# Projecting two of four channel tiles from unnormalised fp32, with the normalisation folded into weights and bias

### Which function is being tuned?

```python
x = x + L0_conv(_gn(x))                    # 7x7, depthwise, filters computed from the image
x = x + L1_conv(_gn(x))

def L1_conv(xf):                           # xf: (b, 512, 4096)
    A  = einsum('mc,bcn->bmn', WA, xf) + bA            # m = 128
    Bm = softmax(einsum('mc,bcn->bmn', WB, xf) + bB, axis=1)
    Vm = softmax(einsum('mc,bcn->bmn', WV, xf) + bV, axis=1)
    gd = einsum('bmn,bkn->bmk', A, Bm)
    Z  = einsum('bmk,bkn->bmn', gd, Vm)
    return einsum('cm,bmn->bcn', WR, Z) + bR
```

### Which lines change?

Tiles 0 and 1 (SPLIT = 2) keep their high and low halves, now in natural pixel order, and all of them are made by GpSimd and ScalarE. Tiles 2 and 3 have none: the sum of X and the convolution is written in fp32 into N, where their halves were, and `mix` multiplies that fp32 directly, with one fp32 matmul a tile, by fp32 weights that VectorE has scaled by the tile's NRM (`fold`). A product of the means with the scaled weights (`bias`) is taken off the bias of the projection (B1x). The last tile's add now waits for all low halves, since their ring of normalised pieces lies in the place of tile 3. The diff, cut to its core:

```diff
-AHEAD = 3
+SPLIT = 2
+LOWS = SPLIT * CHUNKS
+XN_RING = 2
...
+        x1 = [X[:, t, :] for t in range(SPLIT)] + [
+            N[:, t * PHASED:(t + 1) * PHASED].bitcast(F32) for t in range(SPLIT, CT)]
...
 GpSimd, image():
-                for m in range(SHARED):
-                    normalize(i, m + 1)
+                for m in range(LOWS):
+                    if m + 1 < LOWS:
+                        normalize(i, m + 1)
...
                     low(i, m)
-                before_add = (CT - 2) * CHUNKS + LOWS_EARLY + NR
-                for m in range(SHARED + 1, before_add):
-                    normalize(i, m)
+                pool.wait_ge(lo_ready, (i + 1) * LOWS)
+                apart(pool)
                 add_last_tile(i)
-                for m in range(before_add, (CT - 1) * CHUNKS + NR):
-                    normalize(i, m)
 
                 for nt in range(NT):
-                    if nt < CHUNKS - NR:
-                        normalize(i, (CT - 1) * CHUNKS + NR + nt)
...
 ScalarE, image():
                 root(CT - 2, 1)
                 fetch_y(CT - 1, PPT - 2, PPT, range(GC // 2))
-                for m in range(2 * CHUNKS, (CT - 1) * CHUNKS):
-                    high(i, m)
                 root(CT - 1, 1)
-                for m in range((CT - 1) * CHUNKS, (CT - 1) * CHUNKS + AHEAD):
-                    high(i, m)
...
-                    act.activation(bass.AP(YN, (q + SV // 2) % SV * W, [[HW, P], [1, SH], [SV * W, AV], [SH, AH]]),
-                                   bank[5 + q % 2][:, :].rearrange("p (v a b) -> p v a b", v=SH, b=AH),
-                                   ACT.Copy).then_inc(v_read, 1)
+                    act.activation(YN[:, q * CHUNK:(q + 1) * CHUNK], bank[5 + q % 2][:, :], ACT.Copy).then_inc(v_read, 1)
...
 VectorE, image():
+                def fold(t):
+
+                    v.tensor_scalar(MEANS[:, :], ONE[:, :], gm[:, t:t + 1], None, ALU.mult).then_inc(w1_folded, 1)
+                    v.tensor_scalar(W1r[:, t - SPLIT, :], W1r[:, t - SPLIT, :], NRM[:, 0, t:t + 1], W_SCALE, ALU.mult,
+                                    ALU.mult).then_inc(w1_folded, 1)
+
                 spread_in(CT - 2, 1, 1.0)
-                for m in range(SHARED, SHARED + LOWS_MEANWHILE):
-                    low(i, m)
                 variance(CT - 2, 1, 1.0)
-                for m in range(SHARED + LOWS_MEANWHILE, SHARED + 2 * LOWS_MEANWHILE):
-                    low(i, m)
                 scale_out(CT - 2, 1)
-                for m in range(SHARED + 2 * LOWS_MEANWHILE, (CT - 2) * CHUNKS + LOWS_EARLY):
-                    low(i, m)
+                fold(CT - 2)
 
                 y_whole(CT - 1)
+                v.wait_ge(lo_ready, (i + 1) * LOWS)
                 add(CT - 1, range(SH - 1))
                 measure_x1(CT - 1, range(8))
...
-                norm(CT - 1, 1, lows_meanwhile)
-                for m in range((CT - 1) * CHUNKS, (CT - 1) * CHUNKS + AHEAD):
-                    low(i, m)
+                norm(CT - 1, 1)
+                v.wait_ge(bias_done, i * SPLIT + 1)
+                fold(CT - 1)
+                v.wait_ge(bias_done, (i + 1) * SPLIT)
+                ch.after(v.scalar_tensor_tensor(out=B1x[:, :], in0=bank[4][:, 0:QKV], scalar=-1.0 / W_SCALE, in1=B1[:, :],
+                                                op0=ALU.mult, op1=ALU.add))
...
-                    if nt < CHUNKS - AHEAD:
-                        low(i, (CT - 1) * CHUNKS + AHEAD + nt)
...
 TensorE, image():
+                    o = bank[qkv_bank(nt)][:, 0:QKV]
                     for t in tiles:
-                        for lo, wt in ((0, W1h), (0, W1l), (1, W1h)):
-                            mm = pe.matmul(bank[qkv_bank(nt)][:, 0:QKV], pixels(1, t, nt, lo), wt[:, t, :],
-                                           start=(t == 0 and lo == 0 and wt is W1h), stop=(t == CT - 1 and lo == 1))
+                        if t >= SPLIT:
+                            mm = pe.matmul(o, x1[t][:, nt * P:(nt + 1) * P], W1r[:, t - SPLIT, :], start=False, stop=(t == CT - 1))
+                        else:
+                            for lo, wt in ((0, W1h), (0, W1l), (1, W1h)):
+                                mm = pe.matmul(o, pixels(1, t, nt, lo), wt[:, t, :],
+                                               start=(t == 0 and lo == 0 and wt is W1h), stop=False)
                     return mm
 
+                def bias(t):
+
+                    pe.wait_ge(w1_folded, (i * SPLIT + t - SPLIT + 1) * 2)
+                    pe.matmul(bank[4][:, 0:QKV], MEANS[:, :], W1r[:, t - SPLIT, :], start=(t == SPLIT),
+                              stop=(t == CT - 1)).then_inc(bias_done, 1)
...
                 for nt in range(PREFILL):
-                    mix(nt, range(CT - 2))
+                    mix(nt, range(SPLIT))
+                bias(CT - 2)
+                for nt in range(PREFILL):
+                    mix(nt, range(SPLIT, CT - 1))
                 average(GM, CT - 1, 1)
-                pe.wait_ge(lo_ready, i * 32 + (CT - 2) * CHUNKS + early_phases)
-                for nt in range(PREFILL):
-                    mix(nt, range(CT - 2, CT - 1))
+                bias(CT - 1)
```

More of the change, by code:

```diff
@@ L96 @@
 SPREAD_TAPS_AT = {4: 2, 10: 3}
-SHARED, LOWS_MEANWHILE, LOWS_EARLY = CHUNKS + 2, 2, 3
-assert LOWS_EARLY + 3 * LOWS_MEANWHILE >= CHUNKS and SHARED + 2 * LOWS_MEANWHILE <= (CT - 2) * CHUNKS
 X_MEAN_AT = 28
@@ L175, in conv_attention_program @@
         W1 = N[:, CT * PHASED:CT * PHASED + 2 * CT * QKV]
-        W1h, W1l = (W1[:, k * CT * QKV:(k + 1) * CT * QKV].rearrange("p (t o) -> p t o", t=CT) for k in range(2))
+        W1h, W1l = (W1[:, k * SPLIT * QKV:(k + 1) * SPLIT * QKV].rearrange("p (t o) -> p t o", t=SPLIT) for k in range(2))
+        W1r = W1[:, 2 * SPLIT * QKV:].bitcast(F32).rearrange("p (t o) -> p t o", t=CT - SPLIT)
+        assert SPLIT == CT - SPLIT
         WR = N[:, CT * PHASED + 2 * CT * QKV:CT * PHASED + 2 * CT * QKV + 2 * C].bitcast(F32)
         assert CT * PHASED + 2 * CT * QKV + 2 * C <= CT * NROW
[L180 to L184, removed]
+        x1 = [X[:, t, :] for t in range(SPLIT)] + [
+            N[:, t * PHASED:(t + 1) * PHASED].bitcast(F32) for t in range(SPLIT, CT)]
+        assert PHASED == 2 * HW
+        S_AT, S_RING = 2 * PHASED, 2
+        T1_AT = (CT - 1) * PHASED
+        XN1_AT = T1_AT + PACK * TOEP
+        assert S_RING * SREC <= PHASED and XN1_AT + XN_RING * 2 * CHUNK <= CT * PHASED
+        W1f = N[:, XN1_AT:XN1_AT + 2 * SPLIT * QKV].bitcast(F32).rearrange("p (t k) -> p t k", t=SPLIT)
+        assert 2 * SPLIT * QKV <= XN_RING * 2 * CHUNK
         XS = sb("XS", [P, XS_SIZE], F16)
@@ L226, in conv_attention_program @@
               arena[:, tail:tail + 2 * CHUNK].bitcast(F32), arena[:, tail + 2 * CHUNK:tail + 4 * CHUNK].bitcast(F32)]
-        XN1 = [N[:, CT * PHASED - (r + 1) * 2 * CHUNK:CT * PHASED - r * 2 * CHUNK].bitcast(F32) for r in range(NR)]
+        XN1 = [N[:, XN1_AT + r * 2 * CHUNK:XN1_AT + (r + 1) * 2 * CHUNK].bitcast(F32) for r in range(XN_RING)]
         xs_used = X_RING * PACK * XROW
@@ L244, in conv_attention_program @@
         ONE = sb("ONE", [P, P], F32)
+        B1x = sb("B1x", [P, QKV], F32)
         GSEL, QM, SCM = sb("GSEL", [P, P], F32), sb("QM", [P, P // GC], F32), sb("SCM", [P, C // GC], F32)
@@ L257, in conv_attention_program @@
         SCR = F0[:, :, :].rearrange("p t k -> p (t k)")[:, 0:C // GC]
+        MEANS = F0[:, :, :].rearrange("p t k -> p (t k)")[:, 0:P]
         SC, RSC = sb("SC", [P, CT], F32), sb("RSC", [P, CT], F32)
@@ L292, in conv_attention_program @@
         stats_in = sem("stats_in")
+        w1_folded, bias_done = sem("w1_folded"), sem("bias_done")
         var_ready, root_ready = sem("var_ready"), sem("root_ready")
@@ L380, in phased, with by_tile, piece, cells @@
                            [[CT * NROW, P], [XROW if layer == 0 else 2 * PIX, SH], [1, PIX]])
[L382 to L389, removed]
+        def by_tile(v):
+            return v.rearrange("p (q n) -> p q n", n=PIX)
+        def piece(t, k):
+            return X[:, t, k * CHUNK:(k + 1) * CHUNK]
         def residual(t, c):
-            return (bass.AP(X, t * HW + c, [[CT * HW, P], [W, SV], [SV * W, AV], [SH, AH]]),
+            def cells(v):
+                return v.rearrange("p (a v j h) -> p h v a j", v=SV, j=AH, h=SH)[:, c, :, :, :]
+            return (cells(x1[t]), cells(X[:, t, :]),
                     bass.AP(YN, c * PIX, [[HW, P], [SH * PIX, SV], [AH, AV], [1, AH]]))
         def slot(m):
-            return (XN1 if m < (CT - 1) * CHUNKS else XN)[m % NR]
+            return XN1[m % XN_RING]
         def pixels(layer, t, nt, lo):
@@ L570, in image @@
                     if k == PPT + 7:
-                        sp.dma_start(W1f, w1T).then_inc(w1_in, 16)
+                        sp.dma_start(W1f, w1T[:, 0:SPLIT, :]).then_inc(w1_in, 16)
+                        sp.dma_start(W1r, w1T[:, SPLIT:CT, :]).then_inc(w1_in, 16)
                         sp.dma_start(WR, WRT).then_inc(w1_in, 16)
```

(123 more changed lines are left out.)

### Where does the old version spend its time?

The page is one execution under the profiler, slowest core; times in us unless marked ns, Lnnn a source line. Parts: engine busy times, 40 slices in busy tenths (PEclk is TensorE's granted clock), DMA queues, the critical chain, the costliest instruction groups (busy, mean ns, idle before and its releaser), DMA issues.

```text
span 909.1 us, 19767 instructions; the slowest of 8 cores (891.8 to 909.1 us)
## 1 busy us (share of the span) xinstructions
PE 627.7 (69%) x8044; PEld 522.2 (57%) x8044; DVE 625.1 (69%) x1047; ACT 387.2 (43%) x825; POOL 332.4 (37%) x253
## 2 busy tenths in 40 slices
PE   0233765778868962399987576598785875179988
PEld 0233765778868961266643376598685874146643
DVE  4767664545869797769868755454879797774457
ACT  1874530211232445376588743122222355186530
POOL 2657550003025548432266405000307355552210
PEclk9956886988988986689989988699998997579999
DMA  8735316989793932886049993699895854000017
GB/s 277 267 142 188 125 41 170 232 196 195 178 249 95 239 89 64 337 264 234 1 124 314 329 312 122 181 239 263 208 232 146 196 128 115 0 1 1 1 73 297
DMA packets 133626, 155.96 MB, mean 172 GB/s; under 512 B 42912, under 2 KB 108960, under 8 KB 127904
## 3 DMA queue, kind: packets, MB, share of 16 engines
q1 hardware_dynamic: 90176, 121.42, 44.4%
q10 hardware_dynamic: 43360, 33.28, 15.2%
HBM read 83.37 MB, written 71.30 MB: 170 GB/s over the span
## 4 chain that ended last, share of the span: by engine, by line
PE 37%; DVE 24%; DMA 17%; ACT 9%; issue 5%; POOL 3%; ACTq 3%; SPq 2%; DVEq 0%; POOLq 0%
PE bank L1600 13%; PE bank L1626 12%; DVE TW L1290 5%; DMA YN<-convolved 4%; PE bank L1672 4%; DMA XS<-normalized 3%; DVE N L1290 3%; DVE X L1301 3%; DMA convolved<-YS 3%; PE bank L1525 3%; ACT N L845 3%; DVE ST L1131 3%; DVE N L1091 2%; DMA out<-RAW 2%; PE bank L1544 2%
## 5 line engine op out<-in xcount | busy, mean ns | idle before, releaser
L1600 PE MATMUL bank<-XS,TW 128*128 128x120 f16 (+1 forms) x2304 | 159.7, 240 | 77.1 <-DVE TW L1290 48.5
L1600 PEld LDWEIGHTS bank<-XS,TW 128*128 128x128 f16 x2304 | 154.9, 109 | 80.6 <-issue 50.3
L933 ACT ACTIVATE YS<-bank,SCM 128x128 f32<-128x128 f32 x256 | 72.9, 367 | 246.8 <-PE bank L1600 203.4
L1600 PE MATMUL bank<-XS,N 128*128 128x120 f16 (+1 forms) x2304 | 138.9, 223 | 12.1 <-DVE N L1290 8.0
L1626 PE MATMUL bank<-N 128*128 128x384 f16 x768 | 144.2, 342 | 3.5 <-DVE N L1100 2.9
L1600 PEld LDWEIGHTS bank<-XS,N 128*128 128x128 f16 x2304 | 134.8, 100 | 13.3 <-issue 11.4
L694 POOL TENSOR_TENSOR X<-X,YN 128x1024 f32<-128x1024 f32 x10 | 38.9, 3906 | 232.1 <-DMA YN<-convolved 232.1
L1626 PEld LDWEIGHTS bank<-N 128*128 128x128 f16 x768 | 78.3, 102 | 53.2 <-issue 9.9
L1290 DVE COPY TW<-RAW 32x1536 f16<-32x1536 f16 x88 | 60.8, 691 | 56.5 <-PE bank L1600 41.5
L822 ACT ACTIVATE N<-X,NRM 128x512 f16<-128x512 f32 x64 | 80.8, 1305 | 34.2 <-DMA convolved<-YS 13.6
L1131 DVE BATCH_NORM_STATS2 ST<-X 128x6 f32<-128x512 f32 x128 | 80.2, 679 | 13.6 <-POOL X L694 8.0
(11 more groups left out here) (144 smaller groups left out, 1081.0 us busy)
## 6 DMA issues: line engine op xcount, KB each, us to landing
XS<-normalized SPq DMA_DIRECT2D x64, 288.0 KB, 5.4
X<-x SPq DMA_DIRECT2D x16, 1024.0 KB, 17.7
convolved<-YS ACTq DMA_DIRECT2D x64, 256.0 KB, 5.4
YN<-convolved ACTq DMA_DIRECT2D x56, 256.0 KB
RAW<-filters SPq DMA_DIRECT2D x160, 60.0 KB, 4.7
normalized<-N SPq DMA_DIRECT2D x4, 2304.0 KB, 8.4
normalized<-N SPq DMA_DIRECT2D x8, 1152.0 KB, 17.6
layer<-X SPq DMA_DIRECT2D x4, 2048.0 KB, 15.8
```

What stands on the lines that cost most here:

```text
L933: act.activation(YS[:, s, at], bank[k % B_RING][:, at], ACT.Copy, scale=SCM[:, n:n + 1]).then_inc(ys_ready, 1)
L1600: mm = pe.matmul(o, lhs, rhs, start=(n == 0 and wl == 0 and xl == 0), stop=(n == len(blocks) - 1 and wl == 1))
```

### How long did it take before?

| what | before |
|---|---|
| time, median of 3 runs (lowest to highest) | 911.84 us (909.63 to 915.09) |
| the profiled execution: its own time / span on its slowest core | 911.23 / 909.1 us |
| PE busy | 627.7 us (69%) |
| DVE busy | 625.1 us (69%) |
| ACT busy | 387.2 us (43%) |
| POOL busy | 332.4 us (37%) |
| mean of one GpSimd normalisation of a piece (L659) | 1581 ns |
| mean of one GpSimd low half (L681) | 1640 ns |
| mean of one ScalarE high half (L822) | 1305 ns |

### Faster or slower?

New time over old: 0.9898, so faster.

The kernel after the change takes 903.46 us (median of 4 runs, 901.55 to 905.73), the kernel before in the same comparison 913.29 us. The ratio is 0.9898, with a 95% interval of 0.9857 to 0.994. The profiled execution after took 903.65 us, with a span of 901.9 us on its slowest core, where before it was 909.1 us.

The account below looks back on a forecast made before the run. The prediction took the projection, where the change acts, to be bound by TensorE. From 912 us it took off 28 for the stretch before, added 17 for longer blocks and took off 1: 900 us, range 888 to 913.

Parts of the forecast that it names:

- The blocks lose 17 us: Projection's full blocks: two fp32 matmuls replace six fp16 ones, 2.60 us a block, 17 us lost over 27 blocks and two images.
- The stretch before wins 14 us an image: Between the last convolution pack and the full blocks: removing halves of tiles 2 and 3 wins about 14 us an image, 28 in all.
- The adds start 3 us earlier, the measurement 7, the scale 9: After the last convolution pack: adds should start 3 us earlier, the measurement 7, the scale about 9, without lows between steps.
- The middle term: Measurement after the last tile's add, which had waited 3.99 us for GpSimd: should start 7 us earlier.
- From the scale to the first full block it takes 8 us instead of 11: Before the full blocks: folding, bias product and five single fp32 matmuls take some 8 us instead of 11.
- Without the gap TensorE is at full clock when the full blocks begin, worth 2 us: At the first full block: without the gap TensorE should be at full clock, winning another 2 us an image.
- GpSimd's lows end about when the rows land: Before the last add: GpSimd's sixteen normalised pieces and lows should end near 770 us, about when the last convolved rows land.
- the way to a slower kernel: Last add waits for all GpSimd's lows; ending only at 778 us, they leave about 918 us; slower was given 0.17.
- Simpler patterns and a smaller weight split give 1 or 2 us: Access patterns and weight split: simpler patterns and halving the split may give 1 or 2 us more.

### Why was the prediction right?

The forecast was 900 us, 12 less than before; measured are 903.46 us, 9.8 less than the 913.29 of the kernel before in the same comparison. The main cause of the measured outcome is that the folded tiles need no high and low halves between the last convolved rows and the first projected block. That stretch became some 27 to 28 us shorter over the two images, and 17 us of it were paid back in longer blocks. Two runs show it: with the old access patterns put back and only the fold kept, the kernel took 900.86 us, which can't be told from the change's time; and with the two fp32 products of each full block replaced by six fp16 matmuls, everything else kept, it took 878.34 us.

- *The blocks lose 17 us.* Forecast was 2.60 us a block instead of 2.28; the pitch is 2.59. From the first to the last bias add the change takes 74.3 and 73.8 us, and with fp16 products in the full blocks 65.8 and 65.6: 16.7 us over two images. VectorE's measuring of the next image beside image 0's blocks hid none of it. An fp32 product of 384 columns takes 1.29/2 = 0.65 us, an fp16 one 1.95/12 = 0.16. The Trainium skill, page "FP8 and Floating Point Precision", section "TensorE Precision Notes", states that true fp32 takes four passes through the array; the trace agrees, with a ratio of 4.0.
- *The stretch before wins 14 us an image.* In images 0 and 1, by the median of the eight cores, it won 5.3 and 5.1 us from the last eviction to the measurement of tile 3, and 4.5 and 4.5 from there to the first bias add. In the first blocks, where high and low halves of tile 3 had stood between the bias adds, it won 69.6 - 65.8 = 3.8 and 3.6, which the run with fp16 blocks shows without the longer products. That makes 13.6 and 13.2, and 0.5 in image 0 from the simpler copy of V.
- *The adds start 3 us earlier, the measurement 7, the scale 9.* Counted from the start of the last eviction on the slowest core of each (753.91 us after, 758.85 before), the adds start at 12.1 us instead of 15.4, the measurement at 20.5 instead of 25.4, and the scale is out at 29.5 instead of 37.8: 3.2, 4.9 and 8.3 us. The middle term was the most mis-sized. VectorE's three adds now start with GpSimd's and take 8.32 us instead of 6.03. The steps from the measurement to the scale, with no lows between them, won 3.4 us, where the forecast has 2. That these two errors partly offset each other is luck.
- *From the scale to the first full block it takes 8 us instead of 11.* On the core shown it is 791.56 - 783.45 = 8.1 us, and before 808.02 - 796.65 = 11.4. The term held.
- *Without the gap TensorE is at full clock when the full blocks begin, worth 2 us.* Before, TensorE stood still for 5.31 us just ahead of the first full block, and its granted clock was 0.50 from 808 to 812 us. After, the single products lead into that block without a pause, and the clock was 1.00 from 791 to 794 us. What the lower clock cost is the delay from the first full block to the second beyond the steady pitch: 2.1 us on the core shown, but only 1.2 and 1.3 on the median of the eight cores, and nothing after. So the mechanism is right and the term a little too large. The five single products themselves still ran mostly at the lower clock, 0.50 from 784 to 787 us, and took 5.68 us; five of 0.65 us, as in the full blocks, would be 3.2.
- *GpSimd's lows end about when the rows land.* The estimate of 770 us, by the old durations, is 11.2 us after the start of the last eviction. They ended 7.8 us after it, at 761.67 us, 4.4 us ahead of the adds. GpSimd ran beside a VectorE that measured or stood idle, and its last normalisations took 0.77 us each, where the mean before was 1.58. The error cost nothing, and the way to a slower kernel, that the last add waits for the lows, was further off than was thought: even with the slower patterns the lows ended 4.4 us ahead of the adds.
- *Simpler patterns and a smaller weight split give 1 or 2 us.* This is not shown. Only the 0.5 us of the copy of V in image 0 can be read from the parts; no run varied the weight split, and by their times the kernel with the old patterns and the whole change (0.9913 and 0.9898 of the kernel before) can't be told apart.

What the prediction did not see is that these simpler patterns, which it valued at 1 or 2 us, could have brought as much alone. With nothing folded and only the pixel order changed, the kernel took 895.53 us: its stretch is 9.9 us shorter than before, where the whole change has 10.9 left after its longer blocks, and its own blocks keep their 2.28 us. Beside the fold, which takes half of the pieces off the path, the patterns are worth little.

### What carries over to other kernels?

Where a change makes a step longer to make its preparation shorter, count both from the rows of their own stretch: here some 27 us against 17, and the busiest engine became busier while the kernel became faster. Two remedies for one stretch don't add up: with the fold alone the kernel's stretch is 9.9 us shorter, with the pixel order alone 9.9, with both 10.9; so price the cheap one first, and by itself, before the one that costs something elsewhere. A layout that is changed only because another change needs it can be worth as much as that change.

### What did the runs show of the hardware?

**A step of four fp32 values costs VectorE and ScalarE over half more time, GpSimd a fifth.** The same 512 elements of a piece are read contiguously or in steps of four fp32 values. The view of one line gives the shortest, median and longest duration in ns. On VectorE and ScalarE the steps are those of the kernel before:

```profile
L1100 DVE TENSOR_TENSOR N<-N x28: 1034/1060/1439, 340.1 to 794.7; 128x512 f16<-128x512 f32 x28
```

```profile
L822 ACT ACTIVATE N<-X,NRM x64: 1271/1297/1368, 267.2 to 812.3; 128x512 f16<-128x512 f32 x64
```

The kernel with the pixel order alone changed reads contiguously:

```profile
L1105 DVE TENSOR_TENSOR N<-N x28: 677/689/1142, 332.9 to 780.4; 128x512 f16<-128x512 f32 x28
...
L829 ACT ACTIVATE N<-X,NRM x64: 797/800/817, 259.4 to 794.9; 128x512 f16<-128x512 f32 x64
```

On GpSimd the two kernels that differ in the patterns alone are the change with the old patterns put back, and the change:

```profile
L706 POOL TENSOR_TENSOR N<-N x32: 1379/1402/2925, 269.5 to 759.5; 128x512 f16<-128x512 f32 x32
```

```profile
L697 POOL TENSOR_TENSOR N<-N x32: 1152/1179/2868, 273.5 to 760.5; 128x512 f16<-128x512 f32 x32
```

The medians are higher in steps of four by 54% on VectorE, 62% on ScalarE and 19% on GpSimd. The kernel before and the one with the order alone changed give 1630 and 1374 ns on GpSimd, again 19%. GpSimd's normalisation, which reads whole runs of at least 64 values in either order, has the same shortest time in both, 761 and 772 ns. The Trainium skill, page "SBUF — State Buffer", in a note of the section "Door 1: The DMA port swizzle", says that SBUF is read in lines of 16 bytes and each access that crosses to a new line pays; four fp32 values are one such line, and the trace agrees in direction on three engines.

**GpSimd and VectorE lengthen each other.** GpSimd's add of one column takes 2.85 us when VectorE has ended its adds, and 4.56 us when both start together. VectorE's three adds take 6.03 us beside GpSimd's normalisations and 8.32 us when GpSimd adds too; one by one these last three took 2.03, 4.59 and 1.96 us, so that only the second is longer, and it ends 1.81 us after GpSimd's add does, about the time of one add. Seven normalisations took 14.00 us beside VectorE's low halves and adds, and the last ones after the change 0.77 us each, while VectorE measured or stood idle. The Trainium skill, page "SBUF — State Buffer", section "SBUF: two separate sides", says that the two share a pair of ports which one of them holds for a whole instruction. The trace agrees in that both become longer, and its three adds look as if the two engines took turns by whole instructions; that it is a lock no run here shows by itself.
